# Two graph layers on one core: the biases of the first layer's backward pass and of the attention layer move to GpSimd and into the edge loop

## The chip, the core and the metric

The kernel runs on one core of a Trainium2 chip. A core has a matrix engine (TensorE, PE in the profile), a vector engine (VectorE, DVE), an activation engine (ScalarE, ACT), a general engine (GpSimd, POOL) and a queue engine that here only issues transfers (SyncE, SP). They run side by side, each through its own list of instructions, and wait for one another by semaphores. The metric is the device time of one execution in microseconds (us), lower is better.

## What is computed

Two residual layers over a graph of 6250 nodes with 256 features and 100000 edges of 16 types. The first is a relational layer with means over incoming (forward) and outgoing (backward) edges, the second an attention layer with 8 heads of 32 features:

```python
h = relu(layernorm(x))
# relational layer
m_fwd = segment_sum((proj_f[type, src] + forward_bias)  * norm_f, dst)
m_bwd = segment_sum((proj_b[type, dst] + backward_bias) * norm_b, src)
s = h @ loop_weight
x = x + (s + s + self_bias) + m_fwd + m_bwd
# attention layer on the new x
h = relu(layernorm(x));  g = (h @ W).reshape(N, 8, 32)
e = leaky_relu(a_src[src] + a_dst[dst])
alpha = softmax of e over the edges of each dst
x = x + segment_sum(alpha * g[src], dst) + bias
```

As `norm` is one over the number of edges of a node, each of the two biases of the relational layer is added once to each node that has an edge at all: that is the tile `has`, which holds 1 or 0 for each node. The bias of the attention layer is added once to each node.

## The kernel before

The nodes lie in 49 blocks of 128 (the last has 106), one node to a partition. `x_all[:, b, :]` (the same memory as `xr`) holds the current x of block b, 128 x 256 in float32. The edges are sorted on the chip, once by destination and once by source, into 832 tiles of 128 edges.

The stages, with their times in the profiled execution:

1. To 875 us: layer norm, the projections for all forward relations, and the sort.
2. To 3124.5 us: POOL gathers rows of the projections, edge tile by edge tile; PE sums them by node with one-hot matrices; DVE adds the sums into an accumulator, first for the forward, then for the backward pass (`accb`). At the end DVE makes the degrees of the backward pass, `inv[1]` and `has[1]` (`degrees`, L1217 to L1222).
3. To 3246.8 us, called the node stage here: for each block, `finished(b)` adds the mean of the backward pass (L1277), then the backward bias times `has` (L1278), then makes the statistics of the layer norm (L1279); `normalised(b)` (L1273), seven blocks at a time and one chunk later, makes the normalised x. PE turns it and multiplies it with the attention weights, ACT copies the result, and SP stores it as rows of `gtab` (L445). When the last row is stored, SP stores x of blocks 32 to 48 to `x1d` (L448), since their place is used as one of three buffers for gathered edges in the next stage. POOL waits for that store before it starts to gather.
4. To 4662.5 us, the edge loop: 52 batches of 16 edge tiles, three batches to a turn of a hardware loop of 16 turns, and 4 batches behind it. POOL gathers the rows of `gtab` for the sources of the edges (L555); DVE makes maxima, scores and messages (`messages`, L1378), PE sums them, DVE adds the sums into `acch` (`add`, L1385). DVE's order is written out by hand in `batch`: it ends with `add` number 15, and the next batch begins with `messages` and the load of eight block numbers into registers (L368).
5. To the end: DVE makes one over the sum of the weights (`rden`, L1443, L1444), and for each of the 49 blocks three operations: the sums times `rden` (L1450), the attention bias onto x (L1451), and the sum of both (L1453). Before that it waits for x of blocks 32 to 48 to be back from `x1d` (`x1_in`). After each eight blocks SP stores them (L482), and at the end the last block (L484).

`link(..., wait=True)` lets DVE wait until the operation has written its result; with `wait=False` the next may follow at once. POOL does nothing in stages 3 and 5.

## Time and profile before

| | |
|---|---|
| three runs | 4705.15, 4727.4, 4732.7 us; median 4727.4 |
| profiled execution, its own time | 4735.99 us |
| its span, first to last instruction | 4734.1 us |
| mean granted clock of TensorE, share of full speed | 0.761 |
| busy, share of the span | PE 82%, DVE 55%, POOL 56%, ACT 27% |

The trace is of one execution. A row of the timeline gives start and length of an operation in microseconds, the engine, the line of the kernel, the operation and its tiles, and in brackets how long the engine was idle before it and what ended that. "issue" means that the engine waited for nothing that the profile shows, in general for its own sequencer.

### The profile page before, as it was taken

The numbers are of one execution on the slowest core, as the hardware profiler recorded it, in microseconds if no ns is written. First come the engines' busy times: TensorE is split into PE (matmuls) and PEld (weight loads), VectorE is DVE, ScalarE is ACT, GpSimd is POOL, SyncE is SP. The second block draws the span as 40 slices with busy tenths as digits, with TensorE's granted clock in tenths as the row PEclk, the third lists the DMA queues.
The fourth block names the chain that finished last, engine by engine and source line by source line (L and its number), as shares of the span: only waits on it lengthen the run. The fifth ranks groups of instructions, "written<-read, shape, count | busy, mean of one in ns | idle before, by whom it ended". The sixth has DMA issues, their size and how long they took to land.

```text
span 4734.1 us, 56414 instructions
## 1 busy us (share of the span) xinstructions
PE 3885.9 (82%) x11150; PEld 2207.9 (47%) x11151; DVE 2602.9 (55%) x5561; ACT 1284.9 (27%) x2543; POOL 2635.0 (56%) x2774
## 2 busy tenths in 40 slices
PE   6899899899999999888888888865777777777772
PEld 2444444455555555433333333334555555555551
DVE  7668674244444444444444444464666666666667
ACT  2553333222222222100000000013444444444441
POOL 1000000477777777777777777724766666666650
PEclk9999999999999999755555555566666666666666
DMA  6233233566666666633333333334333333333352
GB/s 192 111 139 143 109 133 147 193 204 204 206 204 205 205 204 206 140 96 96 96 96 97 98 97 97 97 58 125 112 108 108 104 107 105 104 99 107 106 95 73
DMA packets 244655, 618.61 MB, mean 131 GB/s; under 512 B 55061, under 2 KB 107433, under 8 KB 244514
## 3 DMA queue, kind: packets, MB, share of 16 engines
q0 software_dynamic: 119808, 330.72, 27.1%
q1 hardware_dynamic: 124706, 286.52, 16.8%
q14 instruction: 115, 0.94, 0.1%
q8 instruction: 26, 0.43, 0.0%
HBM read 388.98 MB, written 228.06 MB: 130 GB/s over the span
## 4 chain that ended last, share of the span: by engine, by line
PE 51%; issue 14%; POOL 14%; DVE 13%; DVEq 3%; DMA 3%; SPq 1%; ACT 1%; POOLq 0%; ACTq 0%
PE bank L825 15%; POOL arena L523 13%; PE bank L918 11%; PE bank L772 9%; PE bank L834 8%; PE bank L880 5%; DVE arena L1046 2%; DMA arena<-table,idxst 2%; DVEq L368 2%; DVE arena L1047 2%; DVE arena L1385 1%; PE bank L781 1%; DVE wreg L1325 0%; PE bank L762 0%; PE bank L904 0%
## 5 line engine op out<-in xcount | busy, mean ns | idle before, releaser
L523 POOL DMA_INDIRECT arena<-table,idxst x1664 | 1702.0, 1023 | 480.8 <-issue 408.2
L834 PE MATMUL bank<-arena 128*128 128x257 f32 x3328 | 1379.5, 532 | 233.0 <-DMA arena<-table,idxst 149.5
L834 PEld LDWEIGHTS bank<-arena 128*128 128x128 f32 x3328 | 723.0, 246 | 991.8 <-issue 469.7
L825 PE MATMUL bank<-wreg,hT 128*128 128x512 f32 x1568 | 742.3, 596 | 9.8 <-ACT hT L637 9.8
L772 PE MATMUL bank<-wreg,hT 128*128 128x512 f32 x1568 | 704.0, 602 | 18.1 <-ACT wreg L584 17.6
L1241 DVE TENSOR_TENSOR arena<-arena,bank 128x257 f32 x832 | 352.1, 423 | 643.0 <-PE bank L834 583.1
L1241 DVE TENSOR_TENSOR wreg<-wreg,bank 128x257 f32 x832 | 352.0, 423 | 577.1 <-PE bank L834 531.4
L1385 DVE TENSOR_TENSOR arena<-arena,bank 128x264 f32 x832 | 356.1, 428 | 267.8 <-PE bank L918 183.4
L511 POOL COPY idxst<-sidx 128x8 int32<-128x8 int32 x2 | 0.4, 196 | 869.4 <-DMA table<-wreg 869.4
L772 PEld LDWEIGHTS bank<-wreg,hT 128*128 128x128 f32 x1568 | 299.5, 194 | 356.8 <-issue 353.2
L643 ACT COPY wreg<-bank 128x512 f32<-128x512 f32 x392 | 229.9, 587 | 792.7 <-PE bank L825 792.7
L825 PEld LDWEIGHTS bank<-wreg,hT 128*128 128x128 f32 x1568 | 294.4, 190 | 235.4 <-issue 188.0
L555 POOL DMA_INDIRECT arena<-gtab,idxst x288 | 296.3, 1029 | 192.6 <-PE bank L918 115.8
L555 POOL DMA_INDIRECT wreg<-gtab,idxst x272 | 282.3, 1038 | 151.3 <-PE bank L918 77.9
L584 ACT COPY wreg<-bank 128x512 f32<-128x512 f32 x392 | 229.8, 586 | 464.9 <-PE bank L772 441.6
L555 POOL DMA_INDIRECT xr<-gtab,idxst x272 | 280.8, 1032 | 134.8 <-issue 78.5
L651 ACT ACTIVATE arena<-arena 128x12936 uint32<-128x12936 uint32 x1 | 11.0, 10986 | 1099.2 <-DVEq L1258 1099.2
L880 PEld LDWEIGHTS bank<-wl,wreg 128*128 128x128 f32 x1664 | 273.6, 255 | 75.6 <-issue 71.5
L880 PE MATMUL bank<-wl,wreg 128*128 x1664 | 274.6, 302 | 36.9 <-issue 36.7
L918 PE MATMUL bank<-arena 128*128 128x264 f32 x576 | 233.8, 559 | 61.3 <-DVE arena L1378 57.4
L1212 DVE TENSOR_TENSOR arena<-iota_row,sloc 128x1024 f32<-128x1024 f16 x208 | 254.3, 1223 | 15.0 <-DVE xr L1227 7.9
L918 PE MATMUL bank<-wreg,arena 128*128 128x264 f32 x544 | 240.1, 602 | 20.8 <-DVE wreg L1378 20.8
(190 smaller groups left out, 3504.8 us busy)
## 6 DMA issues: line engine op xcount, KB each, us to landing
table<-wreg SPq DMA_DIRECT2D x392, 512.0 KB, 2.9
arena<-table,idxst POOLq DMA_INDIRECT x1664, 2.9
wreg<-locd SPq DMA_DIRECT2D x52, 512.0 KB, 3.8
hTd<-hT SPq DMA_DIRECT2D x49, 128.0 KB, 2.6
xin<-hTd SPq DMA_DIRECT2D x49, 128.0 KB, 3.0
out<-xr SPq DMA_DIRECT2D x6, 1024.0 KB
xr<-in_x SPq DMA_DIRECT2D x6, 896.0 KB, 11.1
wreg<-segd SPq DMA_DIRECT2D x52, 96.5 KB
```

The costliest lines, as they stand in the source:

```text
L523: pool.indirect_dma_start(to(slot), None, from_table, bass.IndirectOffsetOnAxis(idxst[:, j, u:u + 1], 0)).then_inc(gathered[slot], 16)
L555: pool.indirect_dma_start(ring[r][:, u, :], None, gtab, bass.IndirectOffsetOnAxis(idxst[:, r, u:u + 1], 0)).then_inc(fetched[r][q], 16)
L584: nc.scalar.copy(stage[:, g // 2 % 2, (g % 2) * 2 * D:(g % 2 + 1) * 2 * D], bank[6 + g % 2][:, :]).then_inc(rel_copied, 1)
L643: nc.scalar.copy(stage[:, g // 2 % 2, (g % 2) * 2 * D:(g % 2 + 1) * 2 * D], bank[g % 2][:, :]).then_inc(rel_copied, 1)
L772: mm = nc.tensor.matmul(bank[6 + g % 2][:, :], hT[:, b % 2, c, :], wrel[:, 2 * g:2 * g + 2, c, :], start=(c == 0), stop=(c == 1))
L825: mm = nc.tensor.matmul(bank[g % 2][:, :], hT[:, 0, c, :], wrel[:, 2 * g:2 * g + 2, c, :], start=(c == 0), stop=(c == 1))
L834: nc.tensor.matmul(bank[4 + u % 4][:, 0:DA], oh[:, u, :], rows[:, u, 0:DA], start=True, stop=True).then_inc(agg_done, 1)
L880: mm = nc.tensor.matmul(bank[3][:, u * H:(u + 1) * H], ohT[:, u * P:(u + 1) * P], adst[:, bass.ds(blks[u % 8] * H, H)], start=True, stop=True)
L918: nc.tensor.matmul(bank[4 + u % 4][:, 0:DH], oh[:, u, :], ring[r][:, u, :], start=True, stop=True).then_inc(summed, 1)
L1212: V.tensor_tensor(slot, iota_row[:, :].unsqueeze(1).to_broadcast([P, HALF, P]), at, ALU.is_equal).then_inc(oh_ready, 1)
L1241: V.tensor_tensor(a, a, bank[4 + u % 4][:, 0:DA], ALU.add).then_inc(acc_free, 1)
L1385: V.tensor_tensor(a, a, bank[4 + u % 4][:, 0:DH], ALU.add).then_inc(added, 1)
```

## The change

Three things change.

The backward bias (L1278) leaves DVE. POOL, behind its last gather of the backward pass and when the degrees are made, goes through the 49 blocks: it multiplies the bias with `has` into the scratch tile `xin`, waits for that, and adds it to x. The multiplication of the next block waits for this addition, since there is one scratch tile. DVE's `finished(b)` waits for POOL's addition of block b before it adds the mean.

The attention bias (L1451) leaves the last stage. For blocks 0 to 31 DVE adds it in the edge loop, at the ends of the first and second of each three batches. For blocks 32 to 48 POOL adds it in the node stage, each once the block is normalised; the store of x1d now waits for these too.

In the last stage a block is two operations. DVE does blocks 0 to 36 in groups of 8, 8, 8, 8 and 5; POOL does blocks 37 to 48 with the same two operations, when `rden` is made and x is back. SP stores the groups of both in turn. DVE waits for x from `x1d` only at block 32.

```diff
+    DVE_BLOCKS = NB - 12
+    DVE_GROUPS = [(b, min(OB, DVE_BLOCKS - b)) for b in range(0, DVE_BLOCKS, OB)]
+    POOL_GROUPS = [(b, min(4, NB - 1 - b)) for b in range(DVE_BLOCKS, NB - 1, 4)] + [(NB - 1, 1)]
...
             sp.wait_ge(x1_done, 1)
+            sp.wait_ge(out_bias, NB - KEPT)
             sp.dma_start(x1d.rearrange("(b p) d -> p b d", p=P), x_all[:, KEPT:NB, :]).then_inc(x1_out, 16)
...
+            for g in range(max(len(DVE_GROUPS), len(POOL_GROUPS))):
+                if g < len(DVE_GROUPS):
+                    sp.wait_ge(fin, g + 1)
+                    store(*DVE_GROUPS[g])
+                if g < len(POOL_GROUPS):
+                    sp.wait_ge(pool_fin, POOL_GROUPS[g][0] + POOL_GROUPS[g][1] - DVE_BLOCKS)
+                    store(*POOL_GROUPS[g])
...
+            pool.wait_ge(deg_ready, 1)
+            for b in range(NB):
+                a = x_all[:, b, :]
+                if b:
+                    pool.wait_ge(src_bias, b)
+                pool.tensor_scalar(xin[:, :], bias_rows[:, 2, :], has[1][:, b:b + 1], None, ALU.mult).then_inc(pool_mul, 1)
+                pool.wait_ge(pool_mul, b + 1)
+                pool.tensor_tensor(a, a, xin[:, :], ALU.add).then_inc(src_bias, 1)
+            for b in range(KEPT, NB):
+                a = x_all[:, b, :]
+                pool.wait_ge(n_xh, b + 1)
+                pool.tensor_tensor(a, a, bias_rows[:, 3, :], ALU.add).then_inc(out_bias, 1)
...
+            pool.wait_ge(den_ready, 1)
+            pool.wait_ge(x1_in, 16)
+            af = acch.rearrange("p (b h f) -> p b h f", h=H, f=F1)
+            for b in range(DVE_BLOCKS, NB):
+                r = af[:, b, :, 0:F_HEAD]
+                xb = x_all[:, b, :].rearrange("p (h f) -> p h f", h=H)
+                pool.tensor_tensor(r, r, rden[:, b, :].unsqueeze(2).to_broadcast([P, H, F_HEAD]), ALU.mult).then_inc(pool_mul, 1)
+                pool.wait_ge(pool_mul, NB + b - DVE_BLOCKS + 1)
+                pool.tensor_tensor(xb, xb, r, ALU.add).then_inc(pool_fin, 1)
...
             def finished(b):
                 a = x_all[:, b, :]
+                dve.wait_ge(src_bias, b + 1)
                 link(V.scalar_tensor_tensor(a, accb[:, b * DA:b * DA + D], inv[1][:, b:b + 1], a, ALU.mult, ALU.add))
-                link(V.scalar_tensor_tensor(a, bias_rows[:, 2, :], has[1][:, b:b + 1], a, ALU.mult, ALU.add))
                 link(V.bn_stats(stats[:, b % CH, :], a))
...
+            def add_bias(b):
+                a = xr[:, bass.ds(b * D, D)]
+                link(V.tensor_tensor(a, a, bias_rows[:, 3, :], ALU.add), wait=False)
...
                 for r in range(3):
                     batch(3 * it + r, r, it, False)
+                    if r < 2:
+                        add_bias(2 * it + r)
...
-            dve.wait_ge(x1_in, 16)
...
-            for b0, n in groups:
+            dve.sem_inc(den_ready, 1)
+            for b0, n in DVE_GROUPS:
+                if b0 == KEPT:
+                    dve.wait_ge(x1_in, 16)
                 for b in range(b0, b0 + n):
                     r = af[:, b, :, 0:F_HEAD]
-                    xb = x_all[:, b, :]
-                    link(V.tensor_tensor(r, r, rden[:, b, :].unsqueeze(2).to_broadcast([P, H, F_HEAD]), ALU.mult), wait=False)
-                    link(V.tensor_tensor(xb, xb, bias_rows[:, 3, :], ALU.add))
-                    xh_ = xb.rearrange("p (h f) -> p h f", h=H)
-                    link(V.tensor_tensor(xh_, xh_, r, ALU.add))
+                    xb = x_all[:, b, :].rearrange("p (h f) -> p h f", h=H)
+                    link(V.tensor_tensor(r, r, rden[:, b, :].unsqueeze(2).to_broadcast([P, H, F_HEAD]), ALU.mult))
+                    link(V.tensor_tensor(xb, xb, r, ALU.add))
                 dve.sem_inc(fin, 1)
```

The order of instructions on three places. First DVE in the node stage, one steady block of the kernel before (lines of before; `xr` is x, `wreg` holds the accumulator `accb`):

```order
L1277 SCALAR_TENSOR_TENSOR xr<-wreg,inv,xr 128x256
L1278 SCALAR_TENSOR_TENSOR xr<-bias_rows,has,xr 128x256 [waits dv]
L1279 BN_STATS stats<-xr 128x6 [waits dv]
L1273 TENSOR_SCALAR xh<-xr,mv,rstd 128x256 [waits n_T,dv]
L1277 SCALAR_TENSOR_TENSOR xr<-wreg,inv,xr 128x256
```

and the same block in the changed kernel (its lines are 40 to 50 higher):

```order
L1320 SCALAR_TENSOR_TENSOR xr<-wreg,inv,xr 128x256 [waits src_bias]
L1321 BN_STATS stats<-xr 128x6 [waits dv]
L1315 TENSOR_SCALAR xh<-xr,mv,rstd 128x256 [waits n_T,dv]
L1320 SCALAR_TENSOR_TENSOR xr<-wreg,inv,xr 128x256 [waits src_bias]
```

The bias operation is gone from DVE, and the first operation of a block waits for POOL. On POOL, behind the 49 pairs of which the last two stand here, the 17 additions of the attention bias follow, and only then the first copy of indices for the edge loop, with its waits:

```order
L555 TENSOR_SCALAR xin<-bias_rows,has 128x256 [waits src_bias]
L557 TENSOR_TENSOR xr<-xr,xin 128x256 [waits pool_mul]
L555 TENSOR_SCALAR xin<-bias_rows,has 128x256 [waits src_bias]
L557 TENSOR_TENSOR xr<-xr,xin 128x256 [waits pool_mul]
L561 TENSOR_TENSOR xr<-xr,bias_rows 128x256 [waits n_xh] x17
L572 COPY idxst<-sidx 128x16 [waits x1_out,x1_done,idx_copied,idx_ready,agg_done,n_out1,n_out0]
```

Before the change nothing stood ahead of that copy. Third, DVE in the edge loop, where the first batch of a turn ends and the second begins (`arena<-arena,bank` is `add` 15, `wreg<-wreg` the messages, TENSOR_LOAD the block numbers), in the changed kernel:

```order
L1427 TENSOR_TENSOR arena<-arena,bank 128x264
L1431 ISA
L1431 TENSOR_TENSOR xr<-xr,bias_rows 128x256
L1420 TENSOR_TENSOR wreg<-wreg 128x32x32 [waits weight_ready]
L376 ISA
L376 TENSOR_LOAD sblk
L1354 REGISTER_ALU [waits seg_in2]
L1356 SCALAR_TENSOR_TENSOR wreg<-wreg,bank 128x128 [waits src_T]
```

The two rows of L1431 are new, one that works out an address and the addition; the rows around them stand as before.

## Rows read from the trace of the kernel before

**Rows 1.** The page's chain that ended last, by engine
```profile
PE 51%; issue 14%; POOL 14%; DVE 13%; DVEq 3%; DMA 3%; SPq 1%; ACT 1%; POOLq 0%; ACTq 0%
```

**Rows 2.** By stretch: length, busy PE, PEld, DVE, ACT, POOL; clock, DMA share, GB/s
```profile
3124.50:3246.80 122.30, 70.77 (x294) 51.54 (x294) 94.46 (x268) 39.58 (x154) 0.00 (x0) 0.79 0.22 75
3246.80:4662.50 1415.70, 1025.40 (x3744) 751.02 (x3744) 877.27 (x2028) 640.04 (x1301) 876.54 (x885) 0.64 0.39 104
4662.50:4734.10 71.60, 0.00 (x0) 0.00 (x0) 61.22 (x149) 0.00 (x0) 0.00 (x0) 0.52 0.27 90
```

**Rows 3.** Groups by line, DVE, node stage: busy us, mean ns; idle before
```profile
L1278 DVE SCALAR_TENSOR_TENSOR xr<-bias_rows,has,xr 128x256 f32<-128x256 f32 x49 | 23.8, 485 | 1.7
```

**Rows 4.** Timeline, node stage: end of degrees, a steady block, the end
```profile
3125.38 0.21 DVE L1222 TENSOR_TENSOR inv<-inv,has 128x49 f32<-128x49 f32 x1
...
3143.55 0.48 DVE L1277 SCALAR_TENSOR_TENSOR xr<-wreg,inv,xr 128x256 f32<-128x256 f32 x1
...
3144.06 0.48 DVE L1278 SCALAR_TENSOR_TENSOR xr<-bias_rows,has,xr 128x256 f32<-128x256 f32 x1
...
3144.58 0.43 DVE L1279 BATCH_NORM_STATS2 stats<-xr 128x6 f32<-128x256 f32 x1
...
3145.37 0.48 DVE L1277 SCALAR_TENSOR_TENSOR xr<-wreg,inv,xr 128x256 f32<-128x256 f32 x1
...
3221.95 0.43 DVE L1279 BATCH_NORM_STATS2 stats<-xr 128x6 f32<-128x256 f32 x1
...
3238.12 0.43 SPq L448 DMA_DIRECT2D x1d<-xr  x1
```

**Rows 5.** POOL's own operations by line, and who waited for its copy L515
```profile
L502 POOL MEMSET xr<- 128x256 f32 x1 | 0.3, 312 | 0.1
L493 POOL TENSOR_SCALAR_AFFINE_SELECT ident<-ident 128x128 f32<-128x128 f32 x1 | 0.3, 286 | 0.2 <-POOL ident L492 0.2
L499 POOL MEMSET ones<- 128x128 f32 x1 | 0.2, 205 | 0.1
...
  POOL arena L523: 17.8, 105
```

**Rows 6.** POOL's copy L541: ns min/median/max; one beside a DVE operation
```profile
L541 POOL COPY idxst<-sidx x53: 188/213/792, 3246.8 to 4575.3; 128x16 int32 x48, 128x16 int32<-128x16 int32 x5
...
3928.80 1.22 DVE L1378 TENSOR_TENSOR arena<-arena 128x1024 f32<-128x1024 f32 x1
...
3929.30 0.78 POOL L541 COPY idxst<-sidx 128x16 int32 x1
```

**Rows 7.** Edge loop, end of a batch: DVE's timeline, waits, and block-number loads
```profile
4112.49 0.43 DVE L1385 TENSOR_TENSOR arena<-arena,bank 128x264 f32 x1 [0.41 <-DVE wreg L1362]
4112.84 1.22 DVE L1378 TENSOR_TENSOR wreg<-wreg 128x1024 f32<-128x1024 f32 x1
4114.84 0.42 DVE L1314 TENSOR_TENSOR_SCAN wreg<-wreg,bank 128x128 f32<-128x128 bf16 x1 [0.79 <-issue]
...
DVE wreg L1314 <- issue: 44.0, 50, 1.1
...
L368 DVEq TENSOR_LOAD <-sblk x312: 1823/1828/2253, 875.5 to 4655.5; - x156
L368 DVEq FUSED_REGOPS  x198: 53/57/72, 875.4 to 4560.0; - x198
```

**Rows 8.** Timeline of the last stage, and the load of x1d
```profile
4643.90 0.39 SPq L479 DMA_DIRECT2D xr<-x1d  x1
...
4665.70 0.42 DVE L1450 TENSOR_TENSOR arena<-arena,wreg 128x256 f32<-128x256 f32 x1
...
4666.95 0.42 DVE L1450 TENSOR_TENSOR arena<-arena,wreg 128x256 f32<-128x256 f32 x1
...
4727.37 0.42 DVE L1453 TENSOR_TENSOR xr<-xr,arena 128x256 f32<-128x256 f32 x1
...
xr<-x1d SPq DMA_DIRECT2D x1, 2176.0 KB, 8.6
```

More of the change, by code:

```diff
@@ L121, in build @@
     OB = 8
-    OG = (NB - 1) // OB
+    DVE_BLOCKS = NB - 12
+    DVE_GROUPS = [(b, min(OB, DVE_BLOCKS - b)) for b in range(0, DVE_BLOCKS, OB)]
+    POOL_GROUPS = [(b, min(4, NB - 1 - b)) for b in range(DVE_BLOCKS, NB - 1, 4)] + [(NB - 1, 1)]
     GR = R // 2
@@ L326, in build @@
         n_out = [sem(f"n_out{j}") for j in range(2)]
+        deg_ready = sem("deg_ready")
+        src_bias = sem("src_bias")
+        out_bias = sem("out_bias")
+        den_ready = sem("den_ready")
+        pool_mul = sem("pool_mul")
+        pool_fin = sem("pool_fin")
         x1_out = sem("x1_out")
@@ L479, in _, with store @@
             sp.dma_start(x_all[:, KEPT:NB, :], x1d.rearrange("(b p) d -> p b d", p=P)).then_inc(x1_in, 16)
-            for g in range(OG):
-                sp.wait_ge(fin, g + 1)
-                sp.dma_start(out[g * OB * P:(g + 1) * OB * P, :].rearrange("(b p) d -> p b d", p=P), x_all[:, g * OB:(g + 1) * OB, :]).then_inc(out_done, 16)
-            sp.wait_ge(fin, OG + 1)
-            sp.dma_start(out[full_rows:N, :], x_all[0:N - full_rows, NB - 1, :]).then_inc(out_done, 16)
-            sp.wait_ge(out_done, 16 * (OG + 1))
+            def store(b0, n):
+                if b0 + n == NB:
+                    sp.dma_start(out[full_rows:N, :], x_all[0:N - full_rows, NB - 1, :]).then_inc(out_done, 16)
+                    n -= 1
+                if n:
+                    sp.dma_start(out[b0 * P:(b0 + n) * P, :].rearrange("(b p) d -> p b d", p=P), x_all[:, b0:b0 + n, :]).then_inc(out_done, 16)
+                return n > 0
+            for g in range(max(len(DVE_GROUPS), len(POOL_GROUPS))):
[5 more added lines that the diff above has]
+                    store(*POOL_GROUPS[g])
+            sp.wait_ge(out_done, 16 * (len(DVE_GROUPS) + len(POOL_GROUPS)))
         NCONST = 9
@@ L1263, in _ @@
             degrees(1, accb)
+            dve.sem_inc(deg_ready, 1)
             link(V.tensor_scalar(sidx[0][:, 0:T], sidx[0][:, 0:T], 4, None, ALU.arith_shift_right))
@@ L1432, in _ @@
             with dve.Fori(0, NLOOP) as it:
-                link.loop(it, 3 * per)
+                link.loop(it, 3 * per + 2)
                 for r in range(3):
                     batch(3 * it + r, r, it, False)
+                    if r < 2:
+                        add_bias(2 * it + r)
             link.end_loop(NLOOP)
+            assert 2 * NLOOP == KEPT
             for n in range(3 * NLOOP, NBATCH):
```

1 line of the change is left out of this document (removed).

## The prediction

> **What bounds the kernel now.** I read the page's chain by engine first: it runs half through PE, and through DVE only for 13% of the span [rows 1]. A share over the whole span says nothing about the three places that change, so I cut the trace into stages. Of those, the table of stages [rows 2] shows the three that matter: from 3124.5 to 3246.8 us the node stage (mean of the backward pass, layer norm, node rows), to 4662.5 the edge loop, to 4734.1 the last stage. The reader is to see that POOL is busy 0.00 us in the node stage and in the last stage while DVE is busy 94.46 of 122.3 us and 61.22 of 71.6 us. In the loop no engine is full: DVE 877, PE 1025, POOL 877 of 1416 us; it is a chain that passes from engine to engine.
>
> In the node stage DVE sets the pace: a block in the steady part takes 1.82 us, from 3143.55 to 3145.37, and is operations one behind the other without a gap, three of them shown, then the normalisation L1273 until the next block begins [rows 4]; the one of the backward bias, L1278, is 0.485 us long, 0.52 us with its wait, and there are 49 [rows 3]. The last statistics end at 3222.38; what follows (normalisation of the last seven blocks, PE, ACT, the store of the last node rows, then the store of x1d at 3238.12) takes another 15.7 us and is unchanged. In the last stage DVE alone works: a block takes 1.25 us, 4665.70 to 4666.95, three operations; the last ends at 4727.79 [rows 8], 6.3 us before the span's end.
>
> **Part 1, the backward bias goes to POOL.** DVE loses 49 x 0.52 = 25.5 us, so by itself it would end its statistics at 3196.9. But it now waits for POOL at each block, and POOL has two operations a block, each waiting for the one before (the scratch tile is one). POOL is idle from before the stage, and starts when the degrees end, at 3125.59 [rows 4]. Its pace is therefore the question.
>
> The trace has no such operation on POOL. Nearest rows [rows 5]: a MEMSET takes 0.205 us for 128 columns and 0.312 for 256, so 0.107 for 128 more and 0.098 fixed. A one-input operation (AFFINE_SELECT) of 128 columns takes 0.286; with the same fixed part, 0.474 for 256. So the multiplication, with one streamed input, lies between 0.31 and 0.47; I take 0.40. The addition has two inputs: 0.47 if the second is free, 0.098 + 2 x 0.376 = 0.85 if it costs a second pass; I take the middle, 0.66. The step from a POOL operation to the one that waits for it was 17.8 us for 105 cases, 0.17 each [rows 5].
>
> Then the two engines get in each other's way. A row pair shows it [rows 6]: a POOL copy of 16 columns, 0.213 us in the median, took 0.78 when it started at 3929.30, inside a DVE multiplication with both inputs in SBUF; it ended at 3930.08, 0.06 behind DVE's end at 3930.02. POOL was held. Whether DVE is held likewise by POOL, no row shows; I take it that it is, since what is held for one is then taken by the other. The Trainium skill ("SBUF — State Buffer", Who interferes with whom) says just this: a VectorE operation with two SBUF inputs and a GpSimd operation that reads SBUF share an interface, and whichever is first blocks the other for its whole length. By that rule my sum stands; without it, the first rival below. DVE's remaining operation of the bias pair, L1277, has two SBUF inputs and 0.48 us; it is released by POOL's addition at the same moment as POOL's next multiplication, and I let it come 0.06 us later, as the copy did. So a cycle on POOL is 0.06 + 0.48 (held) + 0.40 + 0.17 + 0.66 = 1.77 us, which leaves DVE room for its other operations (1.30 without the bias). 49 x 1.77 = 86.7: from 3125.6 to 3212.3, and the last statistics 0.47 later, 3212.8. **Gain 9.6 us.** With the low prices the cycle is 1.49: gain 23.3; with the high ones 2.03: 99.5 us, a loss of 3.2. Without any holding POOL's 1.40 is faster than DVE, and the gain is the whole 25.5.
>
> **Part 2, the attention bias of blocks 32 to 48.** 17 additions on POOL behind those 49 blocks, 17 x 0.83 = 14.1 us, before the store of x1d, and SP's other loads queue behind that store. They run under the 15.7 us from the last statistics to that store, beginning about 1 us earlier: cost nothing, with some 2.6 us to spare. At 0.85 each they take 17.3 and 1 us shows.
>
> **Part 3, 32 additions in the loop.** Two batches of three end with one more DVE addition, between the last `add` and the first `messages` of the next batch. The trace shows that place [rows 7]: the addition at 4112.49, the messages 0.35 us later, then DVE stands idle until the scan at 4114.84, 0.78 us. That idle time is put down to issue in 50 batches, 44.0 us, 0.88 each: DVE's sequencer loads the next block numbers, 1.83 us, and does so whatever the engine does meanwhile. So the engine's 0.35 to 0.46 us fall into idle time, and what stays is what the sequencer needs for one register operation and one more instruction, about 0.16 us: 0.06 for the first by the like one before the load [rows 7], and 0.1 chosen for the second. 32 x 0.16 = **5.1 us lost**; at least 2 (0.06 each), at most 32 x 0.46 = 14.7, if all of it is on the path.
>
> **Part 4, the last stage.** Before: 4665.70 to 4727.79, 62.1 us for 147 operations. Now DVE has 37 blocks of two operations that wait for each other, 74 at 0.46 us (0.42 long, and 0.04 for the wait, as between the rows of the node stage [rows 4]), 34.0 us; POOL has 12 blocks, 24 operations. Without holding that is the stage, a gain of 28.1, and POOL is done after 24 x 0.83 = 19.9. But here every operation of both engines reads two inputs from SBUF. If they alternate, POOL's 24 go by at 0.42 + 0.66 + 0.04 = 1.12 each, 26.9 us, in which DVE does 24; its other 50 take 23.0. Together 49.9. **Gain 12.2 us**; 16.8 with 0.47 for POOL's operation, 7.7 with 0.85. The wait for x1d's return goes from the start to block 32, and is worth nothing: issued at 4643.90, landed 8.6 us later [rows 8]. The last store is now 640 KB where a 1024 KB one stood just before the end, so I leave the 6.3 us behind the last operation as they are (2176 KB took 8.6 us; at worst 2.5 more).
>
> **The sum.** -9.6 + 5.1 - 12.2 = -16.7 us, on the profiled execution's 4736.0: 4719.3. That execution lies 8.6 above the median of the runs, 4727.4; in terms of the runs 4710.7, said as **4711**. The Trainium skill ("GPSIMD Engine Reference", 3.1) has 4497 ns for a two-input addition of 2048 columns, from which I estimate 0.56 to 0.6 for 256; by that the gain would be some 5 to 7 us larger. No run here shows that figure.
>
> **The rivals.** All in terms of the runs.
> 1. *No holding of DVE by POOL.* DVE goes its own pace in both places: -25.5 + 5.1 - 28.1 = -48.5, 4679. For it: no DVE row is seen held; the multiplications stay at 1.22 us though POOL works beside them [rows 6]. Against: POOL is held, and something must be held from it. Chance 0.13.
> 2. *POOL's arithmetic is dear: slower than before.* Each operation 0.14 us above my price eats the gain: 49 x 2 + 24 = 122 operations count, 122 x 0.137 = 16.7. With 0.57 (twice the 0.286) and 0.95 the cycle is 2.23: 109.3 us, the statistics end 13.0 later than before, the 17 additions show 3 us, the last stage still gains 5.3, the loop loses 5.1: +16, 4743. For it: AFFINE_SELECT's 0.286 for 128 columns is more per column than DVE's 0.42 for 256; against: 0.95 lies a ninth above what two full passes give. Chance 0.20. To be slower by over 1% each must cost half a microsecond more than I take.
> 3. *The loop pays in full*, because messages, not the load of block numbers, releases the next step: -9.6 + 14.7 - 12.2 = -7.1, 4720. For it: messages stand right behind the addition [rows 7]; against: the 0.88 us of idle. Chance 0.14.
> 4. *The part for POOL in the last stage isn't done beside DVE's*: DVE, whose operations follow each other within 0.04 us, keeps the interface, and POOL's 19.9 us come after its 34.0. The gain there is 8.2, all in all 4715. Chance 0.08.
>
> **Chances and range.** The forecast has 0.45. About 1% (47 us) is what a measurement of this kernel can tell from no change: its own three runs lie 28 us apart. Faster by over 1% needs rival 1 and a little luck, 0.06; slower by over 1% needs rival 2 far beyond the rows, 0.04; within 1%: 0.90. The range: below, between rival 1 (4679) and low prices with holding (-23.3 + 2 - 16.8, 4689), 4684; above, high prices with the loop in full (+3.2 + 1 + 14.7 - 7.7 = +11, 4739) and part of rival 2, 4740.
>
> **What would show it.** In the node stage: POOL's two operations of a block (multiplication, then addition), one pair each 1.77 us; DVE's L1277 starting right behind POOL's addition, its idle time put down to POOL; the last statistics some 87 us after the degrees. If DVE shows no wait for POOL, rival 1; a pair over 2 us, rival 2. In the loop: the gap between `add` 15 and the next scan longer by 0.16 us at two of three batch ends; 0.4 is rival 3. In the last stage: DVE's operations 1.1 us apart while POOL works and 0.46 afterwards; POOL idle until DVE ends is rival 4. The forecast is wrong altogether if POOL's additions take over 0.8 us, or if DVE's two-input operations start on time inside POOL's.

## The result, and the profile after

The changed kernel takes 4659.6 us (median of four runs, 4656.5 to 4662.2) against 4723.8 for the kernel before (four runs, 4705.2 to 4732.7). The ratio is 0.987, with a 95% interval of 0.984 to 0.990: 64 us or 1.3% faster. The forecast was 4711 us, range 4684 to 4740. It was wrong, and the saving is not where I looked for it.

| | before | after | difference | forecast |
|---|---|---|---|---|
| runs, median | 4723.8 | 4659.6 | -64.2 | -16.7 |
| span of the profiled execution | 4734.1 | 4659.4 | -74.7 | |
| end of degrees to last statistics | 96.8 | 102.2 | +5.4 | -9.6 |
| edge loop, with the batches behind it | 1415.7 | 1357.6 | -58.1 | +5.1 |
| last stage, to the span's end | 71.6 | 50.5 | -21.1 | -12.2 |
| granted clock in the edge loop | 0.64 | 0.70 | | |

The profiled execution of the kernel before took 4736.0 us, more than any of its four runs, and 14 further runs have a median of 4718.9. So the 58 us of the loop are an upper end. A loop of about 1399 us is typical for the kernel before (1415.7 less the 17 us between 4736.0 and 4718.9, an estimate; a kernel with the same loop took 1397.1), and against that the changed kernel's loop gains about 41 us.

The chain of after by engine, which answers to [rows 1], hardly differs; PE has a little less of it:

```profile
PE 48%; POOL 16%; issue 15%; DVE 12%; DVEq 3%; DMA 3%; SPq 1%; ACT 1%; POOLq 0%; ACTq 0%
```

The stages of after, as in [rows 2] (columns: length; busy PE, PEld, DVE, ACT, POOL; clock, DMA share, GB/s). The reader is to see the loop: the same 3744 matmuls keep PE busy for 940 us in place of 1025, at a clock of 0.70 in place of 0.64, while DVE and ACT have the same work in a loop 58 us shorter:

```profile
3123.10:3251.30 128.20, 69.53 (x294) 49.93 (x294) 82.19 (x218) 39.93 (x154) 104.23 (x116) 0.81 0.21 71
3251.30:4608.90 1357.60, 940.09 (x3744) 679.36 (x3744) 887.58 (x2060) 639.08 (x1301) 874.97 (x885) 0.70 0.41 109
4608.90:4659.40 50.50, 0.00 (x0) 0.00 (x0) 42.54 (x77) 0.00 (x0) 17.84 (x24) 0.52 0.38 127
```

**Node stage.** POOL's two operations by line (count, ns min/median/max):

```profile
L555 POOL TENSOR_SCALAR xin<-bias_rows,has x49: 922/1197/1614, 3124.3 to 3222.9; 128x256 f32<-128x256 f32 x49
...
L557 POOL TENSOR_TENSOR xr<-xr,xin x49: 721/724/797, 3126.0 to 3224.2; 128x256 f32<-128x256 f32 x49
```

DVE's wait for them, from the waits of the stage (us in total, times, longest):

```profile
DVE xr L1320 <- POOL xr L557: 23.1, 28, 1.2
```

And a piece of both timelines, where [rows 4] shows DVE before:

```profile
3131.07 1.20 POOL L555 TENSOR_SCALAR xin<-bias_rows,has 128x256 f32<-128x256 f32 x1
3132.35 0.72 POOL L557 TENSOR_TENSOR xr<-xr,xin 128x256 f32<-128x256 f32 x1
3133.17 1.20 POOL L555 TENSOR_SCALAR xin<-bias_rows,has 128x256 f32<-128x256 f32 x1
...
3131.07 0.48 DVE L1320 SCALAR_TENSOR_TENSOR xr<-wreg,inv,xr 128x256 f32<-128x256 f32 x1 [1.15 <-POOL xr L557]
3131.59 0.43 DVE L1321 BATCH_NORM_STATS2 stats<-xr 128x6 f32<-128x256 f32 x1
```

A pair takes 2.10 us (3131.07 to 3133.17), not 1.77: POOL sets the pace, and DVE waits 1.15 us a block in this piece. The multiplication by a column of scalars is the dear one, 1.20 us beside DVE's operation.

**Last stage.** DVE and POOL side by side, then DVE's rows where POOL has ended (before: [rows 8]):

```profile
4628.93 0.79 DVE L1501 TENSOR_TENSOR xr<-xr,arena 128x256 f32<-128x256 f32 x1
4629.75 0.72 DVE L1500 TENSOR_TENSOR arena<-arena,wreg 128x256 f32<-128x256 f32 x1
4630.51 0.79 DVE L1501 TENSOR_TENSOR xr<-xr,arena 128x256 f32<-128x256 f32 x1
4631.33 0.43 DVE L1500 TENSOR_TENSOR arena<-arena,wreg 128x256 f32<-128x256 f32 x1
4631.79 0.43 DVE L1501 TENSOR_TENSOR xr<-xr,arena 128x256 f32<-128x256 f32 x1
...
4629.40 0.80 POOL L604 TENSOR_TENSOR arena<-arena,wreg 128x256 f32<-128x256 f32 x1
4630.27 0.74 POOL L606 TENSOR_TENSOR xr<-xr,arena 128x256 f32<-128x256 f32 x1
```

While POOL works, an operation of each goes by in 0.79 us; without it DVE's is 0.43, one each 0.46 us. POOL's 24 take 18.8 us (4612.23 to 4631.01), and the stretch from the first multiplication to the last addition, 62.1 us before, is 42.4 (to 4654.62).

**Edge loop.** The end of a batch with its new addition on DVE's timeline (before: [rows 7]), and the rows of that addition's line:

```profile
4086.90 0.43 DVE L1427 TENSOR_TENSOR arena<-arena,bank 128x264 f32 x1 [0.41 <-DVE wreg L1404]
4087.24 0.42 DVE L1431 TENSOR_TENSOR xr<-xr,bias_rows 128x256 f32 x1
4087.58 1.22 DVE L1420 TENSOR_TENSOR wreg<-wreg 128x1024 f32<-128x1024 f32 x1
4089.38 0.42 DVE L1356 TENSOR_TENSOR_SCAN wreg<-wreg,bank 128x128 f32<-128x128 bf16 x1 [0.58 <-issue]
```

```profile
L1431 DVEq FUSED_REGOPS  x32: 75/75/75, 3319.9 to 4492.6; - x32
L1431 DVE TENSOR_TENSOR xr<-xr,bias_rows x32: 418/419/421, 3320.2 to 4492.9; 128x256 f32 x32
```

From `add` 15 to the scan it is 2.48 us, 0.13 more than the 2.35 of [rows 7], and DVE's idle time before the scan falls from 0.79 to 0.58: the addition does lie in idle time. Locally this part went as forecast. What didn't is what the chip does with it.

### The profile page after: what moved, and what is told of

It reads as the page before. It is cut to its first block, busy times and chain, and to the rows that moved or that the text cites. A ratio compares the mean times of both kernels' runs of the same rounds, so it can differ in the third digit from the quotient of the medians.

```text
span 4659.4 us, 56522 instructions
## 1 busy us (share of the span) xinstructions
PE 3789.5 (81%) x11150; PEld 2130.1 (46%) x11151; DVE 2582.7 (55%) x5471; ACT 1283.8 (28%) x2543; POOL 2748.8 (59%) x2913
## 4 chain that ended last, share of the span: by engine, by line
PE 48%; POOL 16%; issue 15%; DVE 12%; DVEq 3%; DMA 3%; SPq 1%; ACT 1%; POOLq 0%; ACTq 0%
PE bank L866 15%; POOL arena L542 13%; PE bank L813 10%; PE bank L959 9%; PE bank L875 8%; PE bank L921 4%; DVE arena L1087 2%; DMA arena<-table,idxst 2%; DVE arena L1427 2%; DVE arena L1088 2%; DVEq L376 2%; POOL xin L555 1%; POOL xr L557 1%; PE bank L822 1%; DVE wreg L1367 1%
## 5 line engine op out<-in xcount | busy, mean ns | idle before, releaser
L921 PEld LDWEIGHTS bank<-wl,wreg 128*128 128x128 f32 x1664 | 232.1, 222 | 70.0 <-issue 67.8
L921 PE MATMUL bank<-wl,wreg 128*128 x1664 | 234.7, 277 | 31.2 <-issue 30.6
L729 ACT ACTIVATE arena<-iota_row,sidx 128x128 f32<-128x128 f16 x832 | 253.2, 386 | 3.3 <-PE bank L959 0.6
```

What stands on the lines that cost most here:

```text
L729: nc.scalar.activation(oh[:, u, :], iota_row[:, :], ACT.Square, bias=minus_loc[:, bass.ds(n * 16 + u, 1)]).then_inc(oh_squares, 1)
L921: mm = nc.tensor.matmul(bank[3][:, u * H:(u + 1) * H], ohT[:, u * P:(u + 1) * P], adst[:, bass.ds(blks[u % 8] * H, H)], start=True, stop=True)
```

## What the loop's time hangs on

Take the start of the first scan (L1314, L1356) as the beginning of a batch. In both kernels nearly every batch is of one of two kinds: about 23.8 us (26.7 for the one in which the loop turns), or slow, 29 us (up to 32 for that one); three in each lie between, at 26.2 to 27.2. Three consecutive batches of before, 23.8, 29.0 and 29.2 us, cut where the granted clock changes:

```profile
4091.00:4104.90 13.90, 9.63 (x26) 6.14 (x25) 11.52 (x26) 8.30 (x14) 4.64 (x6) 0.50 0.29 84
4104.90:4115.10 10.20, 7.95 (x49) 6.45 (x48) 5.65 (x15) 3.96 (x11) 7.84 (x8) 1.00 0.40 104
4115.10:4152.60 37.50, 29.75 (x86) 21.42 (x86) 24.00 (x56) 19.18 (x38) 21.71 (x23) 0.50 0.34 93
4152.60:4159.50 6.90, 4.65 (x28) 3.98 (x29) 4.49 (x12) 1.48 (x2) 5.47 (x5) 0.99 0.59 184
```

```profile
L880 PE MATMUL bank<-wl,wreg 128*128 x32 | 4.2, 266 | 0.0
...
L880 PE MATMUL bank<-wl,wreg 128*128 x32 | 7.0, 357 | 0.0
```

The dense part of the slow batch by itself (columns as above) has PE busy without a break, and yet the low clock:

```profile
4127.80:4142.00 14.20, 14.19 (x50) 11.99 (x49) 4.69 (x15) 4.50 (x12) 8.27 (x10) 0.50 0.35 93
```

So the two kinds are the same work with the high clock on the dense part or off it. In the changed kernel 6 of 51 batches are slow (over 28 us), in the kernel before 22 of 51. Why 32 small additions should do that is what the experiments ask. The theories: **A**, the additions lengthen the turn of the loop, and a turn of one length keeps its dense parts where the chip raises the clock, while another drifts off; **B**, the changed node stage lets the loop start at another moment; or it is the additions as such, by place or kind. The later expectations call the first A1, the last A2, and A3 that any pause helps, the more the better.

## Experiments

**One part alone, and the other.** The first kernel is the one before with the loop's additions, and so with one operation less for blocks 0 to 31 in the last stage, and nothing else of the change. The second is the changed one without them. Both edits concern these lines:

```diff
                     batch(3 * it + r, r, it, False)
+                    if r < 2:
+                        add_bias(2 * it + r)
```

> Only the 32 additions of the attention bias in the edge loop, taken out of the last stage, where blocks 0 to 31 are two operations and 32 to 48 still three; all of it on DVE, and the node stage as before. Theory A (the additions at two of three batch ends shift the loop against the chip's clock decisions, so that TensorE gets the high clock more often): the loop, from POOL's first copy of indices to the maximum that begins rden, goes from 1416 to about 1358 us; with 32 x 0.33 us less in the last stage the whole is about 4655 us. Theory B (the loop is fast because the changed node stage lets it start at another moment): the loop stays at 1416 and pays the additions, the whole is about 4719 us.

> The changed kernel without the additions in the loop: blocks 0 to 31 get the attention bias in the last stage, as a third operation on DVE. Theory A: the loop is back at about 1416 us, clock 0.64; with the node stage 6 us longer and the last stage about 6 us shorter than before the whole is the kernel before's, 4724 within 10 us. Theory B: the loop stays at about 1358 us and the whole is about 4667 us.

Their loops, as in the table of stages, first with the additions alone:

```profile
3251.60:4592.80 1341.20, 913.89 (x3744) 654.17 (x3744) 893.77 (x2061) 638.41 (x1301) 913.54 (x885) 0.72 0.41 110
```

and the changed kernel without them:

```profile
3250.00:4630.70 1380.70, 980.28 (x3744) 715.33 (x3744) 877.20 (x2029) 639.34 (x1301) 868.56 (x885) 0.67 0.40 107
```

With the additions alone 4645.3 us (ratio 0.984, 0.982 to 0.986): the whole gain, without any help of POOL, and of these 74 us only 10.7 are the last stage's (71.6 to 60.9 between the profiled executions). Without them 4698.1 us (0.995, 0.993 to 0.997), 39 us above the changed kernel. That speaks for A. But the second is not at the expected 4724: its loop too is shorter than the one of before, though nothing in it was edited. Of its 21 us under the kernel before only some 4 come from the other two places (between the profiled executions the last stage is 9.3 us shorter, and POOL's first copy comes 5.5 us later after the degrees). Six stretches of the first, three batches of 23.9 to 27.0 us, show what is different from before:

```profile
3980.00:3993.70 13.70, 9.43 (x25) 5.98 (x25) 11.34 (x26) 8.16 (x14) 7.30 (x7) 0.50 0.38 105
3993.70:4003.90 10.20, 7.87 (x50) 6.52 (x49) 5.83 (x15) 4.09 (x12) 7.94 (x8) 1.00 0.40 106
4003.90:4017.50 13.60, 8.49 (x25) 5.10 (x24) 11.33 (x25) 8.02 (x14) 10.79 (x10) 0.63 0.40 126
4017.50:4027.80 10.30, 8.02 (x50) 6.63 (x50) 5.88 (x15) 4.23 (x12) 7.91 (x8) 1.00 0.38 105
4027.80:4041.40 13.60, 8.52 (x25) 5.22 (x24) 11.36 (x25) 7.90 (x14) 9.56 (x10) 0.63 0.40 124
4041.40:4051.60 10.20, 7.60 (x48) 6.34 (x48) 4.55 (x13) 4.35 (x12) 7.64 (x9) 1.00 0.41 110
```

In each batch the clock is up 13.6 to 13.7 us after the start, for the whole dense part, and this goes on for 13 of 14 turns (a value of 0.63 in a first part is another short rise there).

**The moment of the start, and a smaller delay.** In the first, POOL fills a scratch tile four times ahead of its first copy of indices; in the second, a DVE operation of one column stands where the addition would.

```diff
+            for i in range(4):
+                pool.memset(xin[:, :], 0.0).then_inc(later, 1)
+                pool.wait_ge(later, i + 1)
             next_indices(0, 0)
...
                     batch(3 * it + r, r, it, False)
+                    if r < 2:
+                        link(V.memset(xin[:, 0:1], 0.0), wait=False)
```

> The kernel before with four fills of a scratch tile on POOL, each waited for, right ahead of its first copy of indices: the loop starts some 2 us later, nothing else changes. Theory A: loop 1416 us as before, the whole 4726 us. Theory B (the moment of the start decides which clock pattern the loop falls into): the loop changes by tens of us, towards 1358.

> The kernel before with one more DVE operation at the two batch ends of a turn where the changed kernel adds the bias, but of a single column (a fill of 128 x 1 of a scratch tile) and with no address to work out. If the few tenths of a us by which DVE's sequencer is late are what matters in theory A: the loop falls to about 1358 us and the whole to about 4667 us. If it needs the addition's own 0.42 us of DVE, or nothing in the loop matters (theory B): loop 1416 us or a little more, the whole 4724 to 4730 us.

Starting later changes nothing: 4719.4 us, ratio 1.000 (0.997 to 1.003). But POOL's first copy came only 1.2 us later here (122.4 us after the degrees, 121.2 before), and in the changed kernel it comes 5.9 us later (127.1). So B falls for this shift, and not for every one: the two other kernels that have before's loop as it was and start it later, the changed one without the additions (126.7) and the one of nine POOL operations further below (129.6), have loops of 1380.7 and 1377.6 us. Whether the later start does that is not shown. It can't be what helps the additions alone, or the tiny and the idle operations that gain: there the copy comes 121.1 to 122.1 us after the degrees.

Operations that do nothing, of one column, save 31 us: 4687.4 us (0.994, 0.992 to 0.996), loop 1370. So it isn't the addition's engine time, and not that anything useful is done; but they save less than the additions. Whether the length of the turn that they make is what differs was then put to the test.

**Idle operations: one, two and four a turn.** In the kernel before, `k` additions into a scratch tile, each waited for, at the ends of the first and second batch (one at the first; one at each; two at each):

```diff
                     batch(3 * it + r, r, it, False)
+                    for _ in range((1, 1, 0)[r]):
+                        link(V.tensor_tensor(xin[:, :], bias_rows[:, 2, :], bias_rows[:, 3, :], ALU.add))
```

> The kernel before with one idle DVE operation a turn of the edge loop (an addition of 128x256 into a scratch tile, waited for), at the end of the first batch: some 0.5 us more a turn, and nothing that anyone uses. An undisturbed turn of three batches was 74.2 us before, 74.75 in the changed kernel, 75.05 with the additions alone; their loops took 1416, 1358 and 1341 us. Theory A1 (what counts is the length of the turn, which at about 75 us repeats in step with the chip's clock decisions and at 74.2 drifts out of step until it falls into the 82 us turn): 74.7 us a turn, the loop about 1362, the whole about 4682 us. Theory A2 (it is the bias additions themselves, by their place or memory): loop some 8 us longer than the kernel before's typical 1399, the whole 4727 us.

> The same with two idle operations a turn, at the ends of the first and the second batch, where the changed kernel adds the bias: about 75.2 us a turn. Theory A1: nearly in step, loop 1340 to 1355, the whole 4660 to 4675 us. Theory A2: 17 us of idle operations on top of 1399, the whole 4736 us.

> The same with four idle operations a turn, two at each of these ends: about 76.2 us a turn. Theory A1: out of step on the other side, slow batches come back, loop at least 1385, the whole at least 4705 us. Theory A3 (any pause at the batch ends helps, the more the better, up to its own cost): no slow batches, 76.2 us a turn, loop about 1360, the whole about 4680 us. Theory A2: 34 us on top of 1399, the whole 4753 us.

One idle operation a turn makes the kernel before 42 us faster, 4667.9 us (0.992, 0.989 to 0.995). Two make it 35 us slower, 4745.6 us (1.009, 1.005 to 1.012), four 98 us slower, 4808.5 us (1.022, 1.018 to 1.026); of that the operations' own time in 16 turns is some 26 and 40 us, an estimate with the 0.8 and 1.25 us given below. "The more the better" (A3) and "only the bias additions" (A2) are both out. With two I had expected 4660 to 4675. An idle operation lengthened its batch by 0.8 us (23.8 to 24.6) and not by 0.5, so that an undisturbed turn would be 75.8 us and not 75.2; none occurs, since in 13 of the 14 turns the third batch is slow, 29.4 us here, and in the other one the second takes 27.4:

```profile
4096.90:4121.50 24.60, 17.73 (x73) 12.66 (x72) 17.29 (x40) 12.25 (x25) 13.07 (x13) 0.71 0.34 92
4121.50:4146.10 24.60, 17.47 (x73) 12.52 (x72) 17.31 (x41) 12.26 (x25) 16.43 (x17) 0.71 0.42 114
4146.10:4175.50 29.40, 19.60 (x73) 14.27 (x72) 16.94 (x39) 12.25 (x25) 20.98 (x22) 0.67 0.41 113
```

**The same delay in another place.** The one idle operation moved to the end of the third batch, where the loop turns:

```diff
-                    for _ in range((1, 0, 0)[r]):
+                    if r == 2:
                         link(V.tensor_tensor(xin[:, :], bias_rows[:, 2, :], bias_rows[:, 3, :], ALU.add))
```

> The kernel before with one idle DVE operation a turn, as in the run with one at the end of the first batch (loop 1352 us, whole 4668 us), but here at the end of the third batch, where the loop turns and every engine waits for some 3 us anyhow. Theory A1 (the length of the turn): again about 74.8 to 75.2 us an undisturbed turn, loop 1340 to 1360, the whole 4660 to 4675 us. Rival: the pause has to come at the end of the first or second batch, where it parts one stretch of TensorE's work from the next; here it changes nothing, the loop is the typical 1399 us of the kernel before plus 9, the whole 4715 to 4725 us.

4673.5 us (0.991, 0.988 to 0.995), loop 1358, as A1 said: the place at the end of the third batch does nearly as well as that at the end of the first, so it isn't the place. All these kernels in one table. A turn is counted from the scan of its second batch to that of the next turn's. An undisturbed turn has no slow batch; its length is the median of those under 76 us, of the 14 whole turns of the profiled execution, and in brackets, where none occurs, worked out as 74.2 and the idle operations (0.8 each, and 1.25 for two in one place, 25.05 - 23.8; for one operation this sum gives 75.0, where 75.2 was measured). The loop is that of the same execution, and "whole" is the median of the runs. These were made on several chips, on which the kernel before took 4710 to 4724 us; the ratios above compare on one chip:

| kernel | undisturbed turn, us | turns under 76 us | loop, us | clock | whole, us |
|---|---|---|---|---|---|
| before | 74.2 | 3 | 1415.7 | 0.64 | 4718.9 |
| starts later | 74.2 | 3 | 1397.1 | 0.66 | 4719.4 |
| two tiny operations | 74.6 | 8 | 1370.1 | 0.68 | 4687.4 |
| changed, without the additions | 74.7 | 7 | 1380.7 | 0.67 | 4698.1 |
| changed | 74.8 | 11 | 1357.6 | 0.70 | 4659.6 |
| additions alone | 75.0 | 13 | 1341.2 | 0.72 | 4645.3 |
| one idle operation, third batch | 75.2 | 9 | 1357.9 | 0.71 | 4673.5 |
| one idle operation, first batch | 75.25 | 10 | 1351.9 | 0.70 | 4667.9 |
| two idle operations | (75.8) | 0 | 1415.0 | 0.68 | 4745.6 |
| four idle operations | (76.7) | 0 | 1492.5 | 0.63 | 4808.5 |

The loop is shortest where the undisturbed turn is near 75.0 us, and longer on both sides. Within a tenth the order isn't strict (74.6, 74.7 and 74.8 have 1370, 1381 and 1358), so what the last tenth is worth is not shown. In the kernel before ten of the 14 turns take 81.9 to 82.3 us, each one fast batch and two slow ones: that too is a pattern that repeats. The clock's rises show the two patterns. With the additions alone the rise ahead of the dense part of the batch from which a turn is counted comes at 3618.2 us and then 11 times running 75.1 us after the last (75.0 once), to 4444.2; in the kernel before it comes at 3941.1 us and then five times running 81.9 us after the last, to 4350.6. The same place two turns behind the first rise shown above (3993.7), in the kernel of the additions alone:

```profile
4130.20:4143.80 13.60, 9.34 (x24) 5.81 (x24) 11.33 (x25) 8.00 (x14) 5.76 (x6) 0.50 0.32 96
4143.80:4154.00 10.20, 7.83 (x49) 6.62 (x50) 5.91 (x15) 4.25 (x12) 7.78 (x8) 1.00 0.42 107
```

An undisturbed turn of 75.0 us keeps to 75.1 within a tenth. One of 74.2 is 0.9 us short of it, and in the kernel before each of the three such turns is followed by one of about 82. The Trainium skill ("TensorE: Matmul & The Clock Gate", Part 1) says that the clock gate runs free and doesn't start anew with the kernel. With that, a turn of the right length would meet the same decision each time. The table and the rises agree; the gate's own rhythm was not varied in any run, so this cause is argued and not shown.

**What bounds the node stage.** POOL's product was made without the column of scalars, into two scratch tiles by turns, one block ahead of the addition:

```diff
...
-                pool.tensor_scalar(xin[:, :], bias_rows[:, 2, :], has[1][:, b:b + 1], None, ALU.mult).then_inc(pool_mul, 1)
...
+                pool.tensor_tensor(rows[:, b % 2, 0:D], bias_rows[:, 2, :], has[1][:, b:b + 1].to_broadcast([P, D]), ALU.mult).then_inc(pool_mul, 1)
```

> The changed kernel, where POOL makes bias times has as a multiplication of two tiles (has spread over 256 columns) in place of a multiplication by a column of scalars, into two scratch tiles by turns, so that it needn't wait for its last result. Theory: the multiplication by scalars, 1.15 us in the mean against 0.73 for the addition of two tiles, and the two waits make the 2.1 us pair that bounds the node stage: the pair becomes 1.45 to 1.6 us, the last statistics come some 75 to 80 us after the degrees in place of 102, the whole 20 to 25 us under the changed kernel, 4635 to 4640 us, if the loop stays as it is (1358). Rival: DVE, held by POOL's operations with two inputs in SBUF, is the bound by then, and at one hold for one operation (1.2 us an addition) the stage stays at 97 us or more.

The whole is 4645.0 us. That is 15 us under the changed kernel, but on a chip where the kernel before took 4710.1; the ratio, 0.988 (0.984 to 0.991), is that of the changed kernel (0.987), so that a gain over it is not shown by the runs. Between the profiled spans it is 23.7 us, of which 12.8 lie in the loop, 1344.8 us with 13 of 14 turns near 75.0, and 8.5 between the degrees and POOL's first copy. The last statistics come 93.1 us after the degrees: better than 102.2, worse than the 75 to 80 expected. Its steady piece, DVE and POOL:

```profile
3132.46 0.87 DVE L1327 SCALAR_TENSOR_TENSOR xr<-wreg,inv,xr 128x256 f32<-128x256 f32 x1 [0.22 <-POOL xr L564]
3133.36 0.43 DVE L1328 BATCH_NORM_STATS2 stats<-xr 128x6 f32<-128x256 f32 x1
...
3132.43 0.61 POOL L555 TENSOR_TENSOR arena<-bias_rows,has 128x256 f32<-128x256 f32 x1
3133.01 0.90 POOL L564 TENSOR_TENSOR xr<-xr,arena 128x256 f32<-128x256 f32 x1
```

The pair is down to 1.55 us as expected, and now it is DVE that is held: L1327 takes 0.87 us where it took 0.48. Later, with the normalisations between, DVE needs 1.66 us a block. Half of the rival was right: DVE becomes the bound, at a smaller price than it said.

The prices by themselves, three of each kind where DVE does nothing:

```diff
+            ops = [lambda: pool.tensor_scalar(xin[:, :], bias_rows[:, 2, :], has[1][:, 0:1], None, ALU.mult),
+                   lambda: pool.tensor_tensor(xin[:, :], bias_rows[:, 2, :], bias_rows[:, 3, :], ALU.add),
+                   lambda: pool.tensor_tensor(xin[:, :], bias_rows[:, 2, :], has[1][:, 0:1].to_broadcast([P, D]), ALU.mult)]
+            for i in range(9):
+                ops[i // 3]().then_inc(later, 1)
+                pool.wait_ge(later, i + 1)
             next_indices(0, 0)
```

> The kernel before with nine operations of POOL on a scratch tile right ahead of its first copy of indices, where DVE is idle: three multiplications by a column of scalars, three additions of two tiles, three multiplications by has spread over 256 columns, each waited for. Theory: alone, the multiplication by scalars takes 0.72 us, and the 1.20 us of the node stage are this and the 0.48 us of the DVE operation that it stands behind. Rival: it takes 0.92 to 1.2 us by itself. The addition 0.72 us, the last form 0.61 us.

```profile
L559 POOL TENSOR_SCALAR xin<-bias_rows,has x3: 922/922/931, 3245.9 to 3247.9; 128x256 f32<-128x256 f32 x3
...
L560 POOL TENSOR_TENSOR xin<-bias_rows x3: 721/722/726, 3248.9 to 3250.5; 128x256 f32<-128x256 f32 x3
...
L561 POOL TENSOR_TENSOR xin<-bias_rows,has x3: 612/612/613, 3251.3 to 3252.7; 128x256 f32<-128x256 f32 x3
```

My theory fell. The multiplication by scalars is 0.92 us by itself, dearer than the addition of two tiles; in the node stage 0.28 us of being held come on top, not 0.48. The one run took 4704.4 us, and its loop, the unedited one, 1377.6 with five turns of 74.2 to 74.7.

**Half of POOL's work to ACT.** ACT makes the products, up to 16 blocks ahead, and POOL only adds:

```diff
+            def times_has(b):
+                if b >= 16:
+                    act.wait_ge(src_bias, b - 15)
+                nc.scalar.activation(rows[:, b % 16, 0:D], bias_rows[:, 2, :], ACT.Copy, scale=has[1][:, b:b + 1]).then_inc(product, 1)
...
-                pool.tensor_scalar(xin[:, :], bias_rows[:, 2, :], has[1][:, b:b + 1], None, ALU.mult).then_inc(pool_mul, 1)
-                pool.wait_ge(pool_mul, b + 1)
-                pool.tensor_tensor(a, a, xin[:, :], ALU.add).then_inc(src_bias, 1)
+                pool.wait_ge(product, b + 1)
+                pool.tensor_tensor(a, a, rows[:, b % 16, 0:D], ALU.add).then_inc(src_bias, 1)
```

> The changed kernel, with the products of bias and has made by ACT (one activation a block, up to 16 blocks ahead in the free gather buffers), so that POOL has one addition a block in the node stage. Theory (the two engines share what one operation with two inputs in SBUF needs, and a block's pace is the sum of such work): POOL is through in 49 x 0.8 = 40 us, DVE is held in these, 1.66 us a block as in the run with two multiplied tiles, and goes at 1.32 afterwards: last statistics some 80 us after the degrees, against 102 and 93; the whole 4635 to 4640 us if the loop stays at 1358, 4625 if it falls to 1345. Rival: ACT, with 49 more operations, becomes the bound: 95 us or more.

4644.3 us (0.984, 0.982 to 0.986). The statistics end 90.7 us after the degrees, and POOL's lateness is gone: DVE waits for other things, by its waits in the node stage

```profile
DVE rstd L1337 <- ACT rstd L714: 7.0, 5, 2.1
...
DVE xh L1322 <- PE bank L905: 5.1, 8, 1.2
```

so a chunk of seven blocks now takes 12.7 us ((3213.2 - 3124.5) / 7). It was 13.6 us in the kernel before ((3222.4 - 3127.1) / 7). With POOL no longer late the edit gives 6 us, not the 25.5 that the operation took on DVE. From the degrees to the last statistics DVE has 14.1 us less to do than before (busy 74.3 us, 88.4 before), but it waits more: 7.0 us for ACT's square root, where it was 1.3, and 5.1 for PE, where it was 1.0. ACT has the products to make in between, busy 48.2 us in place of 30.8, so the rival was right in part; how much of the waits would be left without that is not shown. The loop, the unedited one of the changed kernel, is 1353.4 us. All four runs lie between 4642 and 4647 us, 15 us under the changed kernel in the median, though on another chip and with ratios whose intervals meet (0.982 to 0.986 here, 0.984 to 0.990 there); the additions alone do as well.

**POOL's share of the last stage.** The changed kernel with one block for POOL in place of 12:

```diff
-    DVE_BLOCKS = NB - 12
+    DVE_BLOCKS = NB - 1
```

> The changed kernel, where POOL does one block of the last stage and DVE 48, in place of 12 and 37. From the first multiplication to the last addition it was 42.4 us, with 0.79 us for each step of a pair while both worked. If POOL's share hardly helps, since the two hold each other: 96 x 0.46 = 44.2 us and about 2 us more for the whole. If it is worth what its 24 operations take from DVE: 42.4 + 11 = 53 us.

The stretch is 45.5 us (4609.96 to 4655.45) against 42.4: the 11 blocks that POOL does beyond one are worth 3 us, and the other 17 of the 20 come from two operations a block in place of three. The one run took 4662.4 us.

## Why the prediction was wrong, and where it was right

**What bounds the kernel.** I wrote that in the loop no engine is full and that it is a chain from engine to engine. That was right and not enough. PE is the largest part of the chain, and in the loop [rows 2] gives it a clock of 0.64, between its two levels; the prediction says nothing of that clock, and so leaves the price of PE's work as it is. The step that failed is that of part 3 by which an edit in the loop costs just its own time on the path, 2 to 14.7 us: the change that it makes to the clock was put at nothing without a reason, and the loop came out 41 to 58 us shorter instead. A row for each batch of before would have shown batches of 24 and of 29 us with the same work, and ten turns of 82.0 in place of 74.2: 78 us that go with the clock.

**Part 1, the backward bias: wrong sign.** Forecast a cycle of 1.77 us and -9.6 us; it was 2.10 and +5.4. The term that was mis-sized is the multiplication: 0.40 us (0.31 to 0.47) from AFFINE_SELECT and MEMSET [rows 5], 0.92 measured alone. The addition, 0.66, was 0.72. The hold, 0.54 for the two terms of it, was 0.28. Together +0.52 + 0.06 - 0.26 = +0.32 us a block, times 49 the 15 us between forecast and result. Rival 2 (POOL dear) had the mechanism, with an addition that it made too dear and a multiplication too cheap; its sign was outweighed elsewhere. The estimate for the addition from the Trainium skill ("GPSIMD Engine Reference", 3.1), 0.56 to 0.6, was further from 0.72 than the one from the rows.

**Part 2** held: the 17 additions wait for the normalisations and the store of x1d stands 16.3 us after the last statistics, 15.7 before.

**Part 3, the loop.** The local cost came as forecast: 0.13 us in the rows above; between the changed kernel without and with the additions the fast first and second batches go from 23.88 to 24.02 and from 23.75 to 23.86 us (medians), so 0.12 each and 32 x 0.12 = 4 us, for the 5.1 forecast. That the loop got 58 us shorter all the same (about 41 against the typical loop of before) is in no term and in no rival; that a delay can shorten the time was not on my list.

**Part 4, the last stage.** Right in sign, and too small: 42.4 us in place of 49.9. DVE's 0.46 us an operation was right to the row. The alternation, 1.12 us for an operation of each, was 0.79: the two hold each other, but only in part. The Trainium skill ("SBUF — State Buffer", Who interferes with whom) has the one block the other for its whole length; by that 0.42 + 0.67 = 1.09 us would pass a pair (an estimate, with 0.67 as the mean of POOL's 0.61 and 0.72 alone). The rows show less, here and in the node stage, so full blocking came out too dear in both places.

**The rivals and the chances.** Rival 1 (no holding) is out: DVE's operations with two inputs are stretched to 0.72 to 0.89 beside POOL's in the last stage, and up to 1.03 in the node stage. Rival 3 (loop in full) and 4 (POOL behind DVE) are out. "Faster by over 1%" had 0.06 and came true, by a cause that none of the cases held; the range was a range over the prices of instructions alone. There is luck in the other two places: forecast at -9.6 and -12.2, together -21.8, they came to +5.4 and -21.1, together -15.7. So the sum of the forecast, -16.7, would have looked right if the loop had stayed as it was, with both terms wrong.

## What to carry to other kernels

When the matrix engine's clock in a stage lies between its two levels, lay that stage out batch by batch before costing an edit in it: if equal work takes two different times, a delay of a microsecond or less in a turn can be worth tens, with either sign, and an idle operation of known length in the unchanged kernel is the control that tells such a gain from the edit's own. An elementwise operation moved to GpSimd beside DVE operations with two inputs in SBUF saved less here than its own time on DVE, 6 of 25.5 us at best, and what DVE waits for next sets how much.

## What the runs showed of the hardware

- Whether a loop gets the high clock on its dense matmuls can hang on tenths of a microsecond in the length of its turn: with an undisturbed turn of 75.0 us 13 of 14 turns kept it, with 74.2 three, with some 75.8 and 76.7 none. Where it was kept the rises came 75.1 us apart, where the turns took 82 us they came 81.9 apart. Why the clock stays at 0.50 through the dense part of the batch from 4114.8, which has the same matmuls as the one before it and PE busy 14.19 of 14.20 us, no row shows; that stays open, as does the decision itself.
- GpSimd's multiplication of 128x256 by a column of scalars takes 0.92 us, its addition of two tiles 0.72, its multiplication by a column spread over the row 0.61: the form with fewer inputs is the dearest.
- DVE's normalisation, with one tensor input and two columns of scalars, was stretched too, from 0.41 to 0.90 us beside POOL's addition at 3144.25 in the run with ACT's products; the statistics, one input and no scalars, never (0.43).
- A loop's undisturbed turn differed by up to 0.5 us between kernels whose loop was not edited (74.2 before, 74.7 in the changed kernel without its additions). What in the rest of the program does this, the later start or something else, is not shown.
